# Graph attention on one core: the order of the two halves within a tile's products

## What was changed

Within `product(t)` the matmuls of the flipped half, which stood last, go first; then come the flips of tile t+1, which stood between the two halves; then the half turned by DMA. In tile 0, which has no flipped half, the order stays. The programs of the other engines are not touched.

```diff
                 if t >= NA:
                     pe.wait_ge(scaled_done, t - NA + 1)
+                for u in range(FLIPS[t]):
+                    pe.wait_ge(plo_done, flips_to(t - 1) + u + 1)
+                    for j in range(WIDE[t] // P + u * FB, WIDE[t] // P + (u + 1) * FB):
+                        nc.tensor.matmul(sums, hiT[:, j, :], h_hi[:, j, :], start=(j == WIDE[t] // P), stop=False)
+                        nc.tensor.matmul(sums, hiT[:, j, :], h_lo[:, j, :], start=False, stop=False)
+                        nc.tensor.matmul(sums, loT[:, j, :], h_hi[:, j, :], start=False, stop=False)
+                if 0 < t < NT - 1:
+                    flip(t + 1)
                 pe.wait_ge(thi_in[r], turned_to(t))
-                for j in range(TURNS[t] * WIDE[t] // P):
+                turned = range(TURNS[t] * WIDE[t] // P)
+                for j in turned:
                     if t == 0 and j % TP == 0:
                         pe.wait_ge(hlo_done, j // TP + 1)
-                    nc.tensor.matmul(sums, hiT[:, j, :], h_hi[:, j, :], start=(j == 0), stop=False)
+                    nc.tensor.matmul(sums, hiT[:, j, :], h_hi[:, j, :], start=(j == 0 and not FLIPS[t]), stop=False)
                     nc.tensor.matmul(sums, hiT[:, j, :], h_lo[:, j, :], start=False, stop=False)
                 if t == 0:
                     flip(1)
                 pe.wait_ge(tlo_in[r], turned_to(t))
-                for j in range(TURNS[t] * WIDE[t] // P):
-                    last = nc.tensor.matmul(sums, loT[:, j, :], h_hi[:, j, :], start=False, stop=(j == NT - 1))
-                if 0 < t < NT - 1:
-                    flip(t + 1)
-                for u in range(FLIPS[t]):
-                    pe.wait_ge(plo_done, flips_to(t - 1) + u + 1)
-                    for j in range(WIDE[t] // P + u * FB, WIDE[t] // P + (u + 1) * FB):
-                        nc.tensor.matmul(sums, hiT[:, j, :], h_hi[:, j, :], start=False, stop=False)
-                        nc.tensor.matmul(sums, hiT[:, j, :], h_lo[:, j, :], start=False, stop=False)
-                        last = nc.tensor.matmul(sums, loT[:, j, :], h_hi[:, j, :], start=False, stop=(j == NT - 1))
+                for j in turned:
+                    last = nc.tensor.matmul(sums, loT[:, j, :], h_hi[:, j, :], start=False, stop=(j == turned[-1]))
                 last.then_inc(prod_done, 1)
```

## The program it belongs to

```python
h = x @ W.T                                   # 4096 x 256
e = leaky_relu((h @ a1)[:, None] + (h @ a2)[None, :], 0.2)
e = where(adj == 0, -9e15, e)                 # adj is 4096 x 4096, int32
h_prime = softmax(e, axis=1) @ h
out = layernorm(x + h_prime, axis=-1)         # eps 1e-5
```

## The kernel as it stood

| | |
|---|---|
| time, median of 3 | 465.05 us (464.48 to 466.56) |
| the profiled execution's own time, and its span | 464.09 us, 461.9 us |
| TensorE (PE) busy | 441.1 us, 95% |
| VectorE (DVE) busy | 412.2 us, 89% |
| ScalarE (ACT) busy | 399.4 us, 86% |
| waits of PE ahead of products and flips, all of them between 60 and 110 us | 2.4 us for the half turned by DMA (L716), 1.6 us for the exponential (L701) |

### Its profile

The page is one execution under the profiler, slowest core; times in us unless marked ns, Lnnn a source line. Parts: engine busy times, 40 slices in busy tenths (PEclk is TensorE's granted clock), DMA queues, the critical chain, the costliest instruction groups (busy, mean ns, idle before and its releaser), DMA issues.

```text
span 461.9 us, 9401 instructions
## 1 busy us (share of the span) xinstructions
PE 441.1 (95%) x3844; PEld 398.5 (86%) x3844; DVE 412.2 (89%) x420; ACT 399.4 (86%) x330; POOL 304.8 (66%) x169
## 2 busy tenths in 40 slices
PE   5986997999999999999999999999999999999994
PEld 4975886999999999998999999999999999999883
DVE  4975999999999999999999999999989999999401
ACT  2936879999999999999999999899989899999700
POOL 0000102227989999989999979888866777789425
PEclk9999899999999999999999999999999999999998
DMA  7991469999989999999999999999979999995971
GB/s 242 402 419 82 76 85 318 275 265 288 304 228 277 276 269 301 277 287 287 262 294 270 267 240 272 268 271 275 278 222 275 277 260 295 274 207 111 194 167 42
DMA packets 156458, 115.23 MB, mean 249 GB/s; under 512 B 139648, under 2 KB 152320, under 8 KB 152320
## 3 DMA queue, kind: packets, MB, share of 16 engines
q1 hardware_dynamic: 155728, 114.57, 94.6%
q10 hardware_dynamic: 688, 0.07, 0.1%
HBM read 75.83 MB, written 4.19 MB: 173 GB/s over the span
## 4 chain that ended last, share of the span: by engine, by line
PE 89%; DMA 4%; ACT 3%; DVE 2%; issue 1%; POOLq 0%; POOL 0%; ACTq 0%; DVEq 0%
PE ps L716 12%; PE ps L717 12%; PE ps L722 12%; PE ps L730 12%; PE ps L729 12%; PE ps L728 12%; PE ps L701 11%; PE ps L668 5%; DMA eT<-rows 2%; DMA a<-in_L_gnn_a_dram 1%; PE ps L641 1%; PE ps L654 1%; ACT e L384 1%; ACT rows L354 1%; DVE h_lo L579 1%
## 5 line engine op out<-in xcount | busy, mean ns | idle before, releaser
L311 POOL TENSOR_SCALAR o_sb<-y,mv,rstd 128x256 f32<-128x256 f32 x32 | 133.0, 4156 | 32.9 <-DMA out_dram<-o_sb 31.2
L728 PE MATMUL ps<-h_hi,eT 128*128 128x256 f16 x496 | 135.2, 273 | 0.0
L729 PE MATMUL ps<-h_lo,eT 128*128 128x256 f16 x496 | 135.2, 273 | 0.0
L730 PE MATMUL ps<-h_hi,eT 128*128 128x256 f16 x496 | 135.2, 273 | 0.0
L502 DVE CUSTOM_DVE_ANT_0 e<-mask,nd_row 128x4096 f32<-128x4096 bf16 x30 | 133.6, 4452 | 1.0
L306 POOL TENSOR_TENSOR rstd<-veps,powers 128x1 f32<-128x1 f32 x32 | 114.9, 3591 | 22.7 <-DVE veps L545 22.7
L716 PE MATMUL ps<-h_hi,eT 128*128 128x256 f16 x528 | 117.0, 273 | 2.4 <-DMA eT<-rows 2.4
L392 ACT ACTIVATE e<-e,ebias 128x4096 f32<-128x4096 f32 x32 | 119.0, 3719 | 0.2
L384 ACT ACTIVATE e<-e,s_col 128x4096 f32<-128x4096 f32 x32 | 118.8, 3713 | 0.0
L717 PE MATMUL ps<-h_lo,eT 128*128 128x256 f16 x528 | 117.0, 273 | 0.0
L525 DVE TENSOR_TENSOR rows<-e,rows 128x2048 f16<-128x2048 f32 (+1 forms) x33 | 71.3, 2162 | 7.3 <-ACT rows L405 7.3
(11 more groups left out here) (71 smaller groups left out, 438.1 us busy)
## 6 DMA issues: line engine op xcount, KB each, us to landing
e<-in_adj_dram SPq DMA_DIRECT2D x32, 2048.0 KB, 8.8
eT<-in_x_dram SPq DMA_DIRECT2D x8, 512.0 KB, 8.9
xr<-in_x_dram SPq DMA_DIRECT2D x32, 128.0 KB, 8.4
out_dram<-o_sb SPq DMA_DIRECT2D x32, 128.0 KB, 8.2
eT<-rows SPq DMA_TRANSPOSE x66, 5.2
w_sb<-in_L_gnn_W_dram SPq DMA_DIRECT2D x1, 256.0 KB, 3.5
ident<-in_identity_dram ACTq DMA_DIRECT2D x1, 64.0 KB, 6.5
eT<-nd_row SPq DMA_TRANSPOSE x4, 4.8
```

Source lines behind the costliest of these rows:

```text
L311: nc.gpsimd.tensor_scalar(o_sb[:, t % 2, :], y[:, r, :], mv[:, r, 0:1], rstd[:, r:r + 1], ALU.subtract, ALU.mult).then_inc(norm_done, 1)
L728: nc.tensor.matmul(sums, hiT[:, j, :], h_hi[:, j, :], start=False, stop=False)
L729: nc.tensor.matmul(sums, hiT[:, j, :], h_lo[:, j, :], start=False, stop=False)
L730: last = nc.tensor.matmul(sums, loT[:, j, :], h_hi[:, j, :], start=False, stop=(j == NT - 1))
```

## Expected

The prediction took TensorE to set the pace, its work unchanged, so only waits could move the time: 465.05 plus 5.0 us from the start, and some tenths for tiles with three flipped pieces, gave 470.2 us, range 467.6 to 473.5.

## On the chip

Change in run time: +1.5%.

| | before | after |
|---|---|---|
| time, median | 464.76 us | 471.99 us (471.5 to 472.65, 4 runs) |
| ratio, 95% interval | | 1.0147 (1.0121 to 1.0173) |
| the profiled execution's own time, and its span | 464.09 us, 461.9 us | 472.65 us, 470.5 us |
| PE busy | 441.1 us | 446.3 us |

The changed kernel is 7.2 us slower. The median of before is 464.76 here, where the table ahead has 465.05, since one more run came in.

A forecast was written before the change was run, and what follows sets the result against it.

The forecast's parts named there:

- The direction and its cause: Whole kernel: slower, chance 0.87; tile 2's flipped half, wanted at once, waits 5.5 us for its first low piece.
- The walk through the start: Tiles 1 and 2: waits of 0.9, 0.9 and 5.5 us, the 2.4 us DMA wait gone; tile 2 ends 5.0 late.
- TensorE can't win the loss back: From tile 3 on: low pieces arrive in time, but saturated TensorE keeps the 5.0 us delay.
- The tenths for tiles with three flipped pieces: Tiles with three flipped pieces: some tenths of a us added to the forecast time.
- The rival on the other side: Tile 2: ScalarE reaches casts about 5 us sooner, only DMA wait goes, about 464.5 us; 0.04 faster, 0.09 within half a per cent.

## Afterwards

### Why the prediction was right, and a third of the loss was missing from it

**The direction and its cause held.** The forecast was 470.2 us: 465.05 for the kernel before, 5.0 of waits and some tenths. 471.99 was measured, 7.2 slower than before. The main cause is one wait: TensorE stands 5.36 us ahead of tile 2's flipped half, because the change asks for that half 6.9 us sooner (one half of 48 matmuls, 5.2 us, and one set of 16 flips, 1.7), while ScalarE still casts it behind the next tile's exponential and VectorE passes it behind another tile's masking. With the new order in tiles 1 and 2 alone the kernel took 471.73 us, the same loss; with the new order only from tile 18 on it took 464.82 us, no measurable loss (ratio 1.0001, 0.9982 to 1.002).

**The walk through the start was nearly exact.** Forecast were waits of 0.9 us for tile 1's low piece, 0.9 for tile 2's exponential and 5.5 for tile 2's low piece, less 2.4 us of the wait for the DMA; measured were 0.78, 0.73 and 5.36, less 2.36. It could be done from the trace of the kernel before because the two other engines keep their order, and, in the start, have hardly an idle moment: their rows for tile 2 (casts at 92.41 before, at 93.17 after) moved only by the 0.8 us by which the whole start came later. What they finish when didn't depend on TensorE's order there, and only the moment at which TensorE asks had to be moved.

**The term that was left out is the clock.** The forecast took 0.109 us for a matmul all along, behind the long wait too. Behind the wait of 5.36 us the granted clock was 0.50, and 28 matmuls started 0.213 us apart: 2.9 us. With 46 matmuls on data that nobody reads put into the wait, the clock stayed at 1.00, the flipped half still waited for its low piece, and the kernel took 469.48 us instead of 471.99: 2.5 us of the loss come of the clock, the other 4.9 of the waits. That the range held the time all the same was owed to its width, not to this term.

**That TensorE can't win the loss back held.** From 108 to 440 us the changed kernel starts 3044 matmuls, the kernel before 3043, both with TensorE busy for all 332 us: full as it is, it passed the delay on to the end. Nor did the old order from tile 3 on win it back: 471.73 us.

**The tenths for tiles with three flipped pieces weren't there.** The forecast added them for four later tiles. No wait of TensorE shows between 100 and 440 us, those tiles included. The reserve (the time from a low piece's being ready to its being wanted) grows, but slowly. Low passes of tiles 3 and 12, and the first matmuls of the flipped halves of tiles 2, 3 and 12, in the timelines of the kernel before:

```profile
105.44 2.34 DVE L534 TENSOR_TENSOR eT<-ps,eT 128x1024 f16<-128x1024 f32 x2
...
212.60 2.35 DVE L534 TENSOR_TENSOR eT<-ps,eT 128x1024 f16<-128x1024 f32 x2
```

```profile
97.34 0.27 PE L728 MATMUL ps<-h_hi,eT 128*128 128x256 f16 x1
...
109.56 0.27 PE L728 MATMUL ps<-h_hi,eT 128*128 128x256 f16 x1
...
221.35 0.27 PE L728 MATMUL ps<-h_hi,eT 128*128 128x256 f16 x1
```

Tile 2's first low piece was ready at 95.1 us and wanted at 97.3, 2.3 us of reserve; tile 3's was ready at 106.6 (105.44 and half of a pair of 2.34) and wanted at 109.56, 2.9 us; tile 12's was ready at 213.8 and wanted at 221.35, 7.6 us, more than the 6.9 that the change takes. So tile 3 has too little reserve as well. It makes no wait in the changed kernel, where TensorE, held up at tile 2 and slowed behind it, begins tile 3's flipped half at 111.11 us, though the new order asks for it 6.9 us sooner: the one wait seems to have given the other engines the lead for the tiles behind it. A new order from tile 3 on would then wait there instead, some 6.9 - 2.9 = 4.0 us. Both are worked out from these rows; no run tried them.

**The rival on the other side did not happen by itself.** It was that ScalarE reaches tile 2's casts 5 us sooner, so that only the wait for the DMA goes; the casts came at 93.17 us. Forced by moving casts and low passes ahead of leaky relu and mask, it did take the wait for the low pieces away (0.6 us was left, at tile 1), but the kernel took 496.68 us: the scaling that frees an accumulator then came late, and TensorE stood 28 times, 17.0 us, for it.

### What to carry to other kernels

When an order is changed on one engine, compare for each product the moment at which its input is ready with the moment at which it is now wanted, and do it tile by tile from the first on, where the other engines have little lead yet: a steady stretch that looks roomy says nothing of them. If the busiest engine has no waits in the steady stretch, a new order has nothing to win there, and a single wait that it makes at the start can be paid in full, as here. Price a wait of TensorE with what follows it too: look at the granted clock behind a gap, since busy shares don't show it.

### What the runs showed of the hardware

One wait of 5.36 us took the granted clock to 0.50 (1.2 GHz), and it stayed there through 28 matmuls, 5.9 us, before it rose to 1.00. In the kernel with the new order in tiles 1 and 2 alone the same wait was followed by some 5 us at 0.50. Filling the long wait with matmuls on data that nobody reads kept the clock at 1.00 and won 2.5 us net.

Behind shorter waits it went either way. A wait of 2.36 us for the DMA, in the kernel before, left the clock at 1.00; the wait of 2.06 us at the same place, in the run with the new order from tile 18 on, was followed by 0.50 from 79 to past 82 us, and cost 1.7 us (32 matmuls in 5.17 us instead of 3.51). With casts and low passes moved ahead, two of four waits of 2.83 us were followed by the low clock and two were not. So the length of a wait alone doesn't settle it in these traces: for waits of 2 to 3 us the loss comes or stays away.

The Trainium skill, "TensorE: Matmul & The Clock Gate", section "Loop structure matters more than you think", says that matmuls which start behind a long wait run cold; the trace agrees behind the wait of 5.36 us, with 0.213 us against 0.109 for a matmul of 256 columns.
